# A graph layer on one core: fewer gathers, window widths by a list, and another order in the first and last batches

**Profiler page.** The page is one execution under the profiler, slowest core; times in us unless marked ns, Lnnn a source line. Parts: engine busy times, 40 slices in busy tenths (PEclk is TensorE's granted clock), DMA queues, the critical chain, the costliest instruction groups (busy, mean ns, idle before and its releaser), DMA issues.

```text
span 487.6 us, 13553 instructions
## 1 busy us (share of the span) xinstructions
PE 448.2 (92%) x4827; PEld 395.2 (81%) x4827; DVE 382.6 (78%) x1294; ACT 294.4 (60%) x397; POOL 340.9 (70%) x322
## 2 busy tenths in 40 slices
PE   3377999999999999999999999999999999997782
PEld 2266999999899899988988988988888989884572
DVE  6465678889888888888878878878878878666785
ACT  6038666667767676666766666666666657643402
POOL 1677777777777777777777877778778878786000
PEclk9998999999999999999999999999999999999985
DMA  5555434443434434343342432432432231000000
GB/s 166 157 129 164 134 108 100 127 104 88 126 94 108 104 87 116 84 99 85 83 110 58 102 82 56 113 71 50 96 76 50 51 82 18 7 7 7 2 2 17
DMA packets 28875, 40.48 MB, mean 83 GB/s; under 512 B 7961, under 2 KB 14276, under 8 KB 28794
## 3 DMA queue, kind: packets, MB, share of 16 engines
q1 hardware_dynamic: 17668, 35.91, 25.1%
q0 software_dynamic: 9952, 2.57, 7.0%
q10 hardware_dynamic: 1174, 0.97, 0.8%
HBM read 38.72 MB, written 0.69 MB: 81 GB/s over the span
## 4 chain that ended last, share of the span: by engine, by line
POOL 69%; issue 21%; DVE 6%; PE 1%; DMA 1%; DVEq 1%; POOLq 0%; ACT 0%
POOL mx L398 69%; DVE acc L871 2%; PE picked L713 1%; DVE acc L999 1%; DMA prod<-pick_src 1%; DMA mx<-x_table,src_sb 1%; DVEq L863 0%; PE hps L713 0%; POOLq L121 0%; DVE span_lo L775 0%; DVE sq L740 0%; DVE cen L739 0%; DVE stat L741 0%; DVE src_hl L758 0%; DVE stat L738 0%
## 5 line engine op out<-in xcount | busy, mean ns | idle before, releaser
L398 POOL DMA_INDIRECT mx<-x_table,src_sb x311 | 339.7, 1092 | 107.6 <-issue 92.4
L569 PE MATMUL picked<-pick_hi,hot 128*128 128x208 f16 x946 | 189.1, 255 | 13.4 <-DVE hot L811 8.0
L590 PE MATMUL sums<-prod,hid 128*65 128x80 f32 (+8 forms) x1568 | 191.3, 260 | 5.4 <-DVE prod L847 4.5
L569 PE MATMUL picked<-pick_lo,hot 128*128 128x208 f16 x946 | 188.4, 254 | 0.0
L820 DVE TENSOR_REDUCE mx<-picked 128x32 f32<-128x416 f32 (+1 forms) x246 | 139.9, 569 | 37.1 <-PE picked L569 33.9
L590 PEld LDWEIGHTS sums<-prod,hid 128*65 128x65 f32 x1568 | 159.7, 138 | 9.6 <-DVE prod L847 4.2
L441 ACT ACTIVATE s_sb<-sums 65x480 f32<-65x480 f32 (+5 forms) x206 | 107.8, 533 | 85.0 <-PE sums L590 81.7
L871 DVE TENSOR_TENSOR acc<-z_sb,acc 128x4 f32 (+8 forms) x784 | 110.2, 165 | 24.3 <-issue 6.9
L569 PEld LDWEIGHTS picked<-pick_hi,hot 128*128 128x128 f16 x946 | 93.4, 99 | 38.1 <-issue 36.9
L847 DVE TENSOR_TENSOR prod<-mx,within 128x512 f32<-128x512 f32 (+8 forms) x98 | 105.0, 1071 | 9.8 <-DMA mx<-x_table,src_sb 8.3
L569 PEld LDWEIGHTS picked<-pick_lo,hot 128*128 128x128 f16 x946 | 93.2, 99 | 2.0 <-issue 0.3
(11 more groups left out here) (95 smaller groups left out, 96.6 us busy)
## 6 DMA issues: line engine op xcount, KB each, us to landing
pix<-pick_table SPq DMA_DIRECT2D x24, 320.0 KB
pix<-pick_table SPq DMA_DIRECT2D x24, 287.5 KB
mx<-x_table,src_sb POOLq DMA_INDIRECT x311
pix<-pick_table SPq DMA_DIRECT2D x12, 288.0 KB
ea<-edge_t SPq DMA_DIRECT2D x48, 66.0 KB
pix<-pick_table SPq DMA_DIRECT2D x12, 258.8 KB
pix<-pick_table SPq DMA_DIRECT2D x7, 352.0 KB
pix<-pick_table SPq DMA_DIRECT2D x7, 316.2 KB
```

What stands on the lines that cost most here:

```text
L398: pool.indirect_dma_start(out=mx[:, n % MXB * TB + t, :], out_offset=None, in_=x_table, in_offset=bass.IndirectOffsetOnAxis(ap=src_sb[:, a ...
L569: last = nc.tensor.matmul(to, hot[n % HOTB][:, c, at:at + P], part[:, c, :, :], start=(c == 0 and part is pick_hi), stop=(c == 1 and part ...
L590: last = nc.tensor.matmul(sums[g % SUMB][0:HX, (t - first) * cols:(t - first + 1) * cols], hid[:, n % HB * TB + t, :], product(n)[:, t, :, ...
```

**Starting point.**

| | before |
|---|---|
| median of 3 runs | 488.28 us |
| the profiled execution, its time / its span | 489.39 us / 487.6 us |
| PE (TensorE) busy | 448.2 us (92%) |
| DVE (VectorE) busy | 382.6 us (78%) |
| ACT (ScalarE) busy | 294.4 us (60%) |
| POOL (GpSimd) busy | 340.9 us (70%) |
| chain that ended last | POOL 69%, issue 21%, DVE 6%, PE 1%, DMA 1% |
| first / last gather starts | 15.2 us / 448.4 us |

**Task.**

```python
h = relu(layernorm(x))                                # 3125 nodes x 16
hid = silu(edge_attr @ W1 + b1)                       # 100000 edges x 64
We = (hid @ W2 + b2).reshape(-1, 16, 16)
msg = einsum('ei,eio->eo', h[src], We)
aggr = segment_sum(msg, dst, 3125) / max(count, 1)
out = aggr + h @ root + bias
x = x + silu(layernorm(out) * ln_w + ln_b + h)
```

**Patch.** Three things change together. The width of a round's one-hots is read from a list (the widths of the 25 rounds add up to 154 instead of 175). The number of picked tiles rises by 24, so 287 tiles are gathered instead of 311; what uses these numbers (buffers, banks, waits) follows from the constants. And several calls change places in the first batches and, for the products, in the last.

```diff
+SPANS = (2,) * 3 + (3,) * 3 + (4,) * 2 + (5,) * 3 + (6,) * 2 + (7,) * 3 + (8,) * 3 + (9,) * 3 + (10,) + (11,) * 2
 def span_of(r):
-    return 3 + (r + 1) // 3
-PICKS_OF = {3: (11, 11), 4: (11, 10), 5: (10, 10), 6: (10, 10), 7: (10, 10), 8: (10, 9), 9: (9, 9), 10: (9, 8), 11: (8, 8)}
+    return SPANS[r]
+PICKS_OF = {2: (11, 11), 3: (11, 11), 4: (11, 10), 5: (10, 10), 6: (10, 10), 7: (10, 10), 8: (10, 9), 9: (9, 9), 10: (10, 10), 11: (11, 10)}
 PICKS = [PICKS_OF[span_of(n // PER_ROUND)][n % PER_ROUND] for n in range(NB)]
...
 # sync: the picks of batch 0 go ahead of the table that is gathered from
+            sp.wait_ge(s_hilod, 32)
+            load_picks(0)
             sp.wait_ge(s_xh, 1)
             table = x_table.rearrange("(l h) c -> l h c", h=HIGHS)
             sp.dma_start(table[0:LOW0, :, :], xh[0:LOW0, 0:HIGHS, :]).then_inc(s_table, 16)
             sp.dma_start(table[LOW0:LOW, :, :], xh[:, HIGHS:WINS, :]).then_inc(s_table, 16)
-            sp.wait_ge(s_hilod, 32)
-            load_picks(0)
             sp.wait_ge(s_row, 1)
             load_picks(1)
             load_features(1)
-            sp.wait_ge(s_rel, 2)
+            sp.wait_ge(s_hots, 2)
             load_picks(2)
             for c in range(2, EAB):
                 load_features(c)
+            load_picks(PIXB)
+            sp.wait_ge(s_spanw, 2)
             sp.dma_start(more_table.rearrange("(r k) -> r k", k=HALF), span_more[:, :]).then_inc(s_spand, 16)
-            load_picks(PIXB)
...
 # scalar
             hidden(0)
-            act.dma_start(dst_sb[:, :], dst_edge).then_inc(s_dst, 16)
...
+            act.wait_ge(s_row, 1)
+            act.dma_start(dst_sb[:, :], dst_edge).then_inc(s_dst, 16)
             act.dma_start(root_diag[:, :], root_rows).then_inc(s_rootd, 16)
             act.wait_ge(s_small, 2)
+            distances(1)
+            hots(1)
             hidden(1)
             (the copies into nodes)
-            distances(1)
-            hots(1)
...
-            (the copy of pT into root_part: now in batch 0, slot 0)
...
 # tensor: the matmuls of root move from ahead of batch 0 into its slot 0; that of the totals from slot 1 to 3
...
 # vector
             hots(0)
             select(0, 0)
-            spans()
...
             for j in range(1, len(pick_banks(0))):
                 select(0, j)
...
+                if j == 2:
+                    hots(1)
+                if picks_needed(0, HALF) == j + 1:
+                    products(0, 0)
+            products(0, 1)
-            hots(1)
             for j in range(len(pick_banks(1))):
                 select(1, j)
-            products(0, 0)
-            hots(2)
-            products(0, 1)
+                if j == 1:
+                    spans()
+                if j == 3:
+                    hots(2)
...
-                    for a, at in enumerate((1, 3)):
+                    for a, at in enumerate((1, 3) if n < NB - 2 else (2, 2)):
                         if n + 1 < NB and j == at:
                             products(n + 1, a)
```

More of the change, by code:

```diff
@@ L61 @@
 LAST = 11
-SPAN_MOST = span_of(NR - 1)
+SPAN_MOST = max(SPANS)
 COLS = PER_ROUND * TB * SPAN_MOST
@@ L489, in _ @@
             act.dma_start(close[:, :], close_rows).then_inc(s_par, 16)
-            act.wait_ge(s_root, CH)
-            nc.scalar.activation(root_part[:, :, :], pT[:, 0:WINS * C].rearrange("p (w c) -> p w c", c=C),
-                                 ACT.Copy).then_inc(s_rootc, 1)
             distances(2)
@@ L503, in _ @@
                             hidden(n + 2)
-                    if n == 0 and j == 2:
+                    if n == 0 and j == 0:
+                        act.wait_ge(s_root, CH)
+                        nc.scalar.activation(root_part[:, :, :], pT[:, 0:WINS * C].rearrange("p (w c) -> p w c", c=C),
+                                             ACT.Copy).then_inc(s_rootc, 1)
+                    if n == 0 and j == 4:
                         act.wait_ge(s_total, 1)
@@ L674, in _ @@
                 pick(1, j)
[L675 to L678, removed]
             for n in range(NB):
@@ L687, in _ @@
                         pick(n + AHEAD, j)
-                    if n == 0 and j == 1:
+                    if n == 0 and j == 0:
+                        pe.wait_ge(s_xTc, 1)
+                        pe.wait_ge(s_rootd, 16)
+                        for k in range(CH):
+                            root(k)
+                    if n == 0 and j == 3:
                         pe.wait_ge(s_rootc, 1)
```

**Predicted.** The prediction took GpSimd's gathers to bound the kernel. Of 35 us removed, 23 us would reach the end, plus 1 us for the new start order, with TensorE's terms cancelling: 464 us, range 454 to 476.

**Outcome.** Faster: a run takes 3.2% less time than it did.

The changed kernel takes 472.97 us (median of 4 runs, 471.07 to 474.38) beside 488.66 us for the kernel before on the same chip: 0.968 of the time, 95% interval 0.964 to 0.973, or 15.7 us less. The profiled execution has a span of 470.2 us; before it was 487.6 us.

The account below looks back on a forecast made before the run.

Parts of the forecast that it names:

- GpSimd's gathers hold the kernel from 36 to 450 us: Between about 36 and 450 us GpSimd's 311 gathers, about 1.4 us each, were said to bound the kernel.
- The sign of the bound: Gathers form most of the chain that ended last, and GpSimd waits for a free buffer only 2.1 us in all.
- 24 gathers fewer take 35 us from GpSimd: In batches 5 to 14, 7 gathers at 1.28 us and in batches 29 to 48, 17 at 1.52 us go: 35 us.
- Two thirds of the 35 us: Share of GpSimd's saving forecast to reach the kernel's end: 23 us.
- The added picks and the narrower sums and messages of TensorE cancel: On TensorE, 96 more matmuls at 76 ns, about 7 us, were taken to cancel against sums and messages 12% narrower.
- Where GpSimd speeds up, TensorE and VectorE become the pace: TensorE shows no early idle time, VectorE is busy 43.8 of 50 us there; so not all 35 us reach the end.
- The rival: Tiles not fitting the narrower list run a serial loop, 6 us a window; six give about 492 us; chance of slower 0.04.

**Why the prediction held in its range and missed in two of its steps.**

**What made the kernel faster.** The narrower windows, through TensorE. With only the old widths put back into the changed kernel it took 489.27 us (1.003 of before, 1.000 to 1.005), nothing of the gain left; with the old widths put back on VectorE's one-hots and products alone it took 471.47 us, nothing of the gain lost. The 24 gathers fewer, with the new order, bring nothing with the old widths; with the new ones they keep GpSimd from setting the end, about 5 us: with them put back the kernel took 477.61 us. That kernel keeps 11 us of the gain with all 311 gathers, since the narrower windows help GpSimd too: its last gather started at 436.5 instead of 448.4 us, as a gather took 1047 instead of 1092 ns on average beside the shorter products.

**GpSimd's gathers hold the kernel from 36 to 450 us: wrong, but for the end.** The sign of the bound was read from the chain that ended last (POOL 69%) and from GpSimd hardly ever waiting. Both are true of an engine that runs freely beside the one that sets the pace and ends a little behind it. The chain starts from the last instruction; if the last gather is late, it walks back through all 311, for each follows the one before. But in batch 20 the product started 18.8 us behind its last gather, in batch 40 still 12.2 us; only the last four batches waited for the landing. The waits before the change already said so: VectorE waited 8.3 us for gathers and 33.9 us for TensorE's picks. In those last batches the gathers did set the end: with 946 matmuls of TensorE left out (one run) the kernel before still took 482.98 us, and the end came 38.5 us behind the start of the last gather, as it had before (39.2 us). In the changed kernel it comes 61.7 us behind it. So TensorE's pace and the gathers' end lay a few us apart, and what was taken from one alone soon met the other.

**24 gathers fewer take 35 us from GpSimd: right, and beside the point.** The last gather started at 408.5 instead of 448.4 us, 40 us earlier. With the old widths it came 34 us earlier (414.2 us), and the time was 489.27 us. Two thirds of the 35 us were forecast to reach the end; there nothing did.

**The added picks and the narrower sums and messages of TensorE cancel: mis-sized, and this was the term that decided.** From start to start the picks cost 11.0 us more, the sums 15.1 us and the messages 5.2 us less: 9.3 us net. The prices could be read before the change: a pick matmul takes 89 ns from start to start, where the forecast took 76 ns, the mean of all matmuls in a window; a sums matmul takes 59 ns at widths up to 4, 69 ns at 5, and then some 13 ns for each further column of width, 149 ns at 11. By these prices, an estimate, the picks of 24 more tiles, 96 matmuls, cost 8.5 us and the list takes 10.8 us off the sums alone. With the gathers fixed at 287, list against old widths, the sums and messages differ by 17.4 us from start to start (161.4 to 148.5 and 40.8 to 36.3 us) and the kernel by 16.3 us. Against the kernel before, two more things count beside the 9.3 us: the waits for gathers at the end (5.1 us behind 440 us before, none after) and the order at the start, with which the sums of batch 1 start 3.9 us earlier. These pieces overlap and don't add up to the 15.7 us exactly.

**Where GpSimd speeds up, TensorE and VectorE become the pace: right in part.** TensorE has 85% of the chain after the change, and with 994 of its matmuls left out the kernel took 457.2 us (one run). VectorE comes next: in that kernel TensorE's picks wait 39.4 us for VectorE to empty their buffers, in the changed kernel 6.0 us.

**The forecast of 464 us was 9 us low**, because it took the gathers to pass on 23 us. The measured 472.97 us lies in the range of 454 to 476 us, but by another cause than the one forecast: that the range held is luck. The rival, further passes over tiles that don't fit the list, did not come about: no instruction in the changed kernel's trace touches the tiles of that loop. Its price of 6 us a window comes from no row and no run, and its sum was off: six windows are 36 us and would have made 464 us into 500 us, not 492.

**What to carry to other kernels.**

- A chain that runs through an engine's whole program shows which engine ended last, not which set the pace. Look at how far ahead of its use each result is out, batch by batch: an engine that leads by 19 us for most of the time has slack, and a lead that shrinks to its landing time shows where the slack ends.
- Where two engines have floors a few us apart, lowering one alone brings little: 24 gathers fewer gave 489.27 us, nothing, and 946 matmuls fewer 482.98 us, 6 us of some 84. The narrower widths with all 311 gathers and the new order gave 477.61 us, because they lowered both; together with the fewer gathers it was 472.97 us.
- Price overlapping matmuls from start to start, for each shape, and before two terms are said to cancel.

**What the runs showed of the hardware.**

**A gather that starts while a product runs ends 0.8 us behind it.** Two views of the kernel before, the timeline of GpSimd and that of VectorE in the same two us (start, duration, instruction):

```profile
425.25 0.95 POOL L398 DMA_INDIRECT mx<-x_table,src_sb  x1 [0.30 <-issue]
426.50 2.40 POOL L398 DMA_INDIRECT mx<-x_table,src_sb  x1 [0.31 <-issue]
```
```profile
426.45 1.63 DVE L847 TENSOR_TENSOR prod<-mx,within 128x1408 f32<-128x1408 f32 x1 [1.46 <-PE sums L590]
```

A gather alone takes 0.95 us; the one that starts 0.05 us behind a product of 1.63 us takes 2.40 us and ends 0.82 us behind the product. Over that trace 79 of the 311 gathers started while a product ran. They took 1.46 us on average, and 75 of them ended 0.78 to 0.86 us behind the product. The 73 that a product overlaps but that started ahead of it took 0.96 us, as did those with no product beside them (159, 0.97 us). With the products at the old widths the 287 gathers took 1082 ns on average (all widths old) and 1088 ns (VectorE's alone), with the list's 1062 ns.

The Trainium skill, page "SBUF — State Buffer", section "SBUF: two separate sides", says that VectorE and GpSimd share a pair of ports to SBUF, that the instruction that starts first holds it to its end while the other waits, and names VectorE operations with two inputs in SBUF among those that contend for it with a GpSimd operation that reads SBUF. The trace agrees for a product that starts first: the product reads `mx` and the one-hot from SBUF, the gather its indices, and the gather is done some 0.8 us after the product. The other way round the trace does not show it: the products with 896 columns take 1.08 us, started during a gather (9) or not (3).

In the changed kernel this is worth 6 us to GpSimd, and nothing to the time: with the old widths on VectorE alone the last gather started at 414.8 instead of 408.5 us. With all 311 gathers, the list and the new order moved GpSimd's floor by 12 us (last gather at 436.5 instead of 448.4 us).

**Sums of 32, 48 and 64 columns cost the same.** From start to start a sums matmul takes 59 ns at each of these. So the widths of 2 and 3 in the first rounds bring TensorE's sums no more than 4 would. This fits the starts of the sums: from batch 1 to batch 10 the changed kernel gains 0.2 us on the kernel before, and from batch 10 to batch 30 it gains 8.1 us.
